# A ring of four PSUM banks for the scores and three for the transposes, in place of five and two, in an attention kernel on one core

**Profiler page.** The page is one execution under the profiler, slowest core; times in us unless marked ns, Lnnn a source line. Parts: engine busy times, 40 slices in busy tenths (PEclk is TensorE's granted clock), DMA queues, the critical chain, the costliest instruction groups (busy, mean ns, idle before and its releaser), DMA issues. The chain is left out here.

```text
span 1100.6 us, 18765 instructions
## 1 busy us (share of the span) xinstructions
PE 1024.3 (93%) x6579; PEld 852.9 (77%) x6579; DVE 764.3 (69%) x2350; ACT 597.7 (54%) x1096; POOL 305.0 (28%) x312
## 2 busy tenths in 40 slices
PE   4899899998999999999899999899999999989853
PEld 3677677787888888887799889788888888869842
DVE  6767656567777777777488720677777777747787
ACT  6642322446666666666335532566666666652366
POOL 1000000005444444443032100344444444421304
PEclk9899999999999999999999999999999999999985
DMA  6042410568512122113203346441211211320403
GB/s 147 24 159 79 118 45 25 114 159 188 113 38 62 39 47 53 39 34 107 106 1 123 95 115 131 123 94 38 62 38 39 62 38 39 113 87 1 95 3 94
DMA packets 50758, 84.98 MB, mean 77 GB/s; under 512 B 15230, under 2 KB 33506, under 8 KB 50412
## 3 DMA queue, kind: packets, MB, share of 16 engines
q1 hardware_dynamic: 50668, 83.82, 30.7%
HBM read 36.50 MB, written 21.61 MB: 53 GB/s over the span
## 5 line engine op out<-in xcount | busy, mean ns | idle before, releaser
L1274 POOL TENSOR_SCALAR probs<-probs,mass_inv 125x1250 f32<-125x1250 f32 x160 | 211.1, 1319 | 343.1 <-DVE mass_inv L1401 343.1
L1392 DVE CUSTOM_DVE_ANT_0 probs<-banks,scores_bias 125x416 f32<-125x416 f32 (+1 forms) x480 | 267.2, 582 | 45.9 <-PE banks L1294 41.5
L1294 PE MATMUL banks<-k_stack,q_stack 128*125 128x416 f32 (+1 forms) x960 | 294.6, 392 | 2.1 <-DVEq L1379 2.1
L1308 PE MATMUL banks<-ident,probs 125*125 125x125 f32 x1600 | 258.6, 276 | 8.1 <-DVE probs_t L1383 5.9
L1308 PEld LDWEIGHTS banks<-ident,probs 125*125 125x125 f32 x1600 | 240.4, 187 | 32.0 <-issue 22.3
L1362 ACT ACTIVATE probs<-probs,neg_peak 125x1250 f32<-125x1250 f32 x160 | 213.4, 1334 | 54.4 <-DVE neg_peak L1415 54.4
L1349 ACT ACTIVATE probs_t<-banks 125x500 f32<-125x500 f32 x320 | 152.6, 478 | 107.7 <-PE banks L1308 107.7
L1323 PE MATMUL banks<-probs_t,v_pair 125*64 125x250 f32 x1600 | 186.2, 379 | 0.9 <-ACT probs_t L1349 0.9
L1294 PEld LDWEIGHTS banks<-k_stack,q_stack 128*125 128x125 f32 x960 | 143.8, 188 | 30.4 <-issue 16.3
L1323 PEld LDWEIGHTS banks<-probs_t,v_pair 125*64 125x64 f32 x1600 | 107.5, 136 | 54.2 <-ACT probs_t L1349 1.3
L1383 DVE COPY probs_t<-banks 125x500 f32<-125x500 f32 x160 | 108.1, 676 | 54.5 <-PE banks L1308 54.5
(11 more groups left out here) (256 smaller groups left out, 1409.3 us busy)
## 6 DMA issues: line engine op xcount, KB each, us to landing
q_stack<-q_split SPq DMA_DIRECT2D x160, 125.0 KB, 2.3
scores_bias<-edge_bias SPq DMA_DIRECT2D x8, 1171.9 KB
edge_bias<-bias_row SPq DMA_DIRECT2D x10, 585.9 KB
k_stack<-k_lo SPq DMA_DIRECT2D x16, 312.5 KB, 4.4
resid<-residual SPq DMA_DIRECT2D x2, 2500.0 KB, 9.8
values<-v_stage SPq DMA_DIRECT2D x2, 1680.0 KB
residual<-t SPq DMA_DIRECT2D x4, 625.0 KB, 3.0
xs<-in_x SPq DMA_DIRECT2D x5, 480.0 KB
```

The source lines that it names most:

```text
L1274: nc.gpsimd.tensor_scalar(probs[:, u % 4, :], probs[:, u % 4, :], mass_inv[:, u % 4:u % 4 + 1], 1.0, ALU.mult, ALU.mult).then_inc(att["pro ...
L1294: mm = nc.tensor.matmul(pb[0:NT, t % 5, 0:sn], q_stack[:, n % 2, half, part, tile * NT:(tile + 1) * NT], k_stack[:, head * N + s0:head * N ...
L1308: mm = nc.tensor.transpose(pb[0:NT, 5 + t % 2, j * NT:(j + 1) * NT], probs[:, u % 4, (j0 + j) * NT:(j0 + j + 1) * NT], ident[0:NT, 0:NT])
L1392: nc.vector.tensor_tensor_reduce(out=probs[:, slot % 4, s0:s0 + sn], in0=pb[0:NT, t % 5, 0:sn], in1=scores_bias[:, (n % GROUPS) * GROUP + ...
```

**Old kernel.**

| | before |
|---|---|
| median of 3 runs | 1103.1 us (1102.02 to 1103.13) |
| profiled execution | 1102.37 us, of which the span from the first to the last instruction is 1100.6 us |
| TensorE busy in the span | 1024.3 us (93%) |
| VectorE, ScalarE, GpSimd busy | 764.3, 597.7, 305.0 us |
| mean granted TensorE clock | 0.978 of full speed |
| attention of the two layers | from about 243 to 533 us and from about 694 to 984 us |

**Reference program.**

```
for l in range(L):                                   # L = 2 layers, H = 8 heads of DH = 64
    q = ((x @ Wq[l].T + bq[l]) * scaling).reshape(n, H, DH)
    k = (x @ Wk[l].T).reshape(n, H, DH)
    v = (x @ Wv[l].T).reshape(n, H, DH)
    scores = jnp.einsum('ehd,ehd->eh', q[tgt], k[srcidx])
    m = segment_max(scores, tgt)
    p = jnp.exp(scores - m[tgt])
    s = segment_sum(p, tgt)
    w = p / (s[tgt] + 1e-16)
    agg = segment_sum(w[:, :, None] * v[srcidx], tgt)
    attn = agg.reshape(n, D) @ Wo[l].T + bo[l]
    x = _batchnorm(x + attn, ...)
    x = _batchnorm(x + relu(x @ W1.T + b1) @ W2.T + b2, ...)
```

**Patch.** The scores get a ring of four banks (t % 4, banks 0 to 3), the transposes one of three (4 + t % 3, banks 4 to 6). As a unit has three groups, each group then always has the same bank, copied out by the same engine. The initial credit of `s_free` goes from 5 to 4, and with it the counts in `stacked` and at the end of the layer. The core of the diff:

```diff
-                         pb[0:NT, 5 + (3 * u + i) % 2, 0:jn * NT].rearrange("p (j n) -> p j n", j=jn))
+                         pb[0:NT, 4 + i, 0:jn * NT].rearrange("p (j n) -> p j n", j=jn))
...
-                sp.wait_ge(att["s_free"], 5 + 12 * (n - 1))
+                sp.wait_ge(att["s_free"], 4 + 12 * (n - 1))
...
                         pe.wait_ge(att["s_free"], t + 1)
                         for part in range(2):
-                            mm = nc.tensor.matmul(pb[0:NT, t % 5, 0:sn],
+                            mm = nc.tensor.matmul(pb[0:NT, t % 4, 0:sn],
...
                         (j0, jn), t = PARTS[i], 3 * u + i
-                        if t >= 2:
-                            e = part_engine[(t - 2) % 3]
-                            pe.wait_ge(att[f"t_free{e}"], freed(e, t - 1))
+                        if t >= 3:
+                            e = part_engine[i]
+                            pe.wait_ge(att[f"t_free{e}"], freed(e, t - 2))
                         for j in range(jn):
-                            mm = nc.tensor.transpose(pb[0:NT, 5 + t % 2, j * NT:(j + 1) * NT],
+                            mm = nc.tensor.transpose(pb[0:NT, 4 + t % 3, j * NT:(j + 1) * NT],
...
-                    dve.sem_inc(att["s_free"], 5)
+                    dve.sem_inc(att["s_free"], 4)
...
-                            out=probs[:, slot % 4, s0:s0 + sn], in0=pb[0:NT, t % 5, 0:sn],
+                            out=probs[:, slot % 4, s0:s0 + sn], in0=pb[0:NT, t % 4, 0:sn],
...
-                            dve.wait_ge(att["s_free"], 5 + 3 * slot + 3)
+                            dve.wait_ge(att["s_free"], 4 + 3 * slot + 3)
```

More of the change, by code:

```diff
@@ L1263, in _ @@
                     sp.dma_start(resid[:, :, :], res_d).then_inc(oph["res"], 16)
-                    sp.wait_ge(att["s_free"], 5 + 3 * UNITS)
+                    sp.wait_ge(att["s_free"], 4 + 3 * UNITS)
                     sp.dma_start(wo_nat[:, :, :], weight(gnn["Wo"], DC)[:, ds(layer * DC, DC), :]).then_inc(oph["wo"], 16)
```

**Forecast.** TensorE was taken to bound attention, so only pauses between its instructions could be won. Steady pairs 1.4, starts 0.1 and drains 1.7 us sum to 3.2 us, forecasting a median of 1099.9 us, range 1096.5 to 1102.8.

**Effect.** Run time stayed within half a per cent, down by 0.35%.

| | before | after |
|---|---|---|
| median of 6 runs each | 1102.63 us | 1098.63 us (1098.16 to 1099.49) |
| ratio of the runs | | 0.9965, interval 0.9952 to 0.9978 |
| profiled execution's span | 1100.6 us | 1096.3 us |
| TensorE busy in the span | 1024.3 us | 1020.5 us |

The change makes the kernel 0.35% faster, 4.0 us on the medians, against 3.2 us forecast. That is beyond the 0.2% that can be told. The clearest view is where the profiled execution spends its time between a few marks on TensorE. A mark is the first weight load of a slot's scores, and at the end of the drain the last weight load of the values.

A forecast was written before the change was run, and what follows sets the result against it.

The forecast's parts named there:

- the pause before the odd slot's transposes: Odd slot's first transposes: 0.21 us waiting for VectorE's copy to empty one of two banks; a third bank removes it.
- The list of waits: Weight-load pauses over the kernel: 84 before the transposes, 22.3 us; 77 before the scores, 30.3 us, put to values.
- the rival of the bigger gain: Odd slot's third score finds its bank free: 0.12 us a pair, 10.2 us in all, 1092.9 us; chance 0.10.
- Gain of 0.12 us a pair if nothing else held: Steady pair of slots: without the transposes' pause the next score comes 0.12 us earlier, all else equal.
- The 0.38 us behind the values: Pause before a pair's first score: fixed cost of going from values to a full-width load; it stays.
- The new wait: Odd slot's third score waits for VectorE's chunk 1 of the even slot; load at 516.62 not 516.64, 0.02 us better.
- the lower of the two bounds: Release to held score's load: 0.05 us taken, from one one-semaphore wait at the loop's start; upper bound 0.11 us.
- The start: First seven slots of each layer: VectorE and ScalarE set the pace, TensorE has slack; estimated gain 0.05 us a layer.
- The drain: End of each layer, no scores left: the transposes' third bank brings the last values batches forward, 0.84 us a layer.
- The clock: Granted clock stays 1.00 through both loops; rival: it swings, 5 pairs of 70 add 33 us, 1133 us, chance 0.02.
- The dearer release: Held third score: 0.11 us from release to load makes pairs 7.08 us, 1104.1 us in all; slower, chance 0.09.
- no change that can be told: Release costs 0.01 to 0.03 us more than 0.05, only loop ends pay: 1101.3 to 1103.4 us, chance 0.23.

The follow-up runs named there:

- the score ring alone: Kernel before with only the score ring cut from five banks to four, two kept for the transposes: ratio 0.9997, median 1101.45 us.
- VectorE's order alone: Kernel before, five and two banks, with VectorE scoring chunk 1 before the former unit's inverse: 1097.09 us, ratio 0.9957.
- the order that frees the third score too: Changed kernel with VectorE scoring chunk 1 before the former unit's inverse: 1086.42 us, ratio 0.9873.
- three banks: Changed kernel with a score ring of three banks in place of four: 1159.51 us, ratio 1.0517.
- both kernels with three score banks: Changed kernel with three score banks in place of four: 1159.51 us; the same with VectorE scoring chunk 1 before the inverse: 1097.75 us.

**Why the prediction was right, point by point.**

- *What bounds the kernel, and what the pause before the odd slot's transposes is.* Right. It went with the third bank (0.31 us in place of 0.51), and neither the score ring alone nor VectorE's order alone moves it.
- *The list of waits.* Two of its readings were loose. Of the 22.3 us at the transposes only 14.7 lie in the pairs (72 pauses of 0.205 us); 5.4 are in the starts and 2.1 in the drains. Of the 30.3 us at the scores, 72 pauses of 0.375 us stand behind values, 27.0 us in all; the other five are in slots 0 to 7. The forecast did not use either total, but the rival of the bigger gain cited the 22.3 us.
- *Gain of 0.12 us a pair if nothing else held.* Nearly right: 7.036 without, 6.925 with the order that frees the third score too, 0.111 us.
- *The 0.38 us behind the values is a fixed cost.* Right: it stands in every kernel run here, 0.374 to 0.376 us each time.
- *The new wait, its place and its release.* Right: the third score of the odd slot, 0.05 us behind VectorE's accumulator read, the lower of the two bounds, in every pair (0.053 to 0.055). The choice of that bound rested on one place of the trace before, and it was that choice that set the sign of the steady term. The pair came to 7.013 us for the 7.02 worked out. From slot 8 to 78 that is 0.79 and 0.78 us, 1.6 us for the 1.4 of the sum, as the gain is 0.022 us a pair and not 0.020.
- *The start.* The size was right (0.05 us each), the picture incomplete. The four-bank ring also holds eight scores in slots 0 to 7 of a layer, 4.7 us in all, the longest the third score of slot 2 for 1.5 us; the prediction did not name them. Holds there need not cost: with four score banks alone the third score of slot 2 is held as long, and the start is 23.39 and 23.37 us, as before. VectorE and ScalarE set the pace there, as VectorE's order alone shortens it. That such holds can cost was seen with three banks.
- *The drain.* Right: 0.88 us a layer for 0.84. The groups stand 1.44 and 2.96 us behind the drain's first (519.27 and 520.79 against 517.83), where the prediction had 1.45 and 2.96. The 0.04 us over come from the last step: the last batches start 0.07 us behind the end of VectorE's copy, where 0.11 was added.
- *The sum.* 3.4 us in attention for 3.2. The medians differ by 4.0, with an interval of 2.4 to 5.3 (0.9978 and 0.9952 of 1102.63). The kernel before, run again beside the experiments, had medians of 1101.55 to 1101.58, which would make it 2.9. So the medians bear out about 3 to 4 us, and the trace alone tells 3.4 from 3.2. The median itself was forecast at 1099.9 and came to 1098.63: 0.8 us of that is the gain, 0.5 the kernel before, which had been taken at 1103.1 and measured 1102.63.
- *The clock.* It stays at 1.00 through both loops after the change, with the new pause in them. Neither the pause of 0.08 us in each pair nor the one of 0.81 us with three banks lowers it (there the first layer's window from 249 to 525 us shows 1.00 too):

```profile
249.00:525.00 276.00, 273.70 (x2024) 230.42 (x2022) 208.79 (x782) 182.81 (x337) 122.56 (x115) 1.00 0.31 76
705.00:978.00 273.00, 270.35 (x2010) 227.02 (x2012) 203.49 (x760) 178.21 (x327) 118.83 (x111) 1.00 0.27 65
```

These windows are the changed kernel's, columns as in the earlier trace rows. The rule of the Trainium skill on cycling through PSUM banks ("TensorE: Matmul & The Clock Gate", "A second HAM failure mode: psum-queue depth-cycling") did not come to bear in any ring tried here: the granted clock is 1.00 in the attention windows of every kernel run.

What fell of the rivals: the bigger gain needed the chain to end 0.1 us earlier by itself; it ends 3.91 us into the pair in both kernels, and only another order of VectorE moves it. The dearer release did not happen. The case of "no change that can be told" needed 0.01 us more at the release; it was the nearest.

**What to carry to other kernels.**

A ring's length is worth what the release is late for, no more. Find for each held bank which instruction frees it and what that one waits for: the fourth score bank was worth 0.81 us a pair or 0.12, depending on one move on the engine that frees it. When a wait goes, look at the next instruction with a ring of its own before counting the gain: here 0.11 us a pair came free and 0.09 were taken again by a wait that was hidden before, and moving one release off the loop gave them back. With what it won at the start, that one move was worth 12 us (1098.63 to 1086.42 on the medians, 1.1%), three times the change studied here. Where a load is longer than the distance between loads, a short pause does not show as idle time; measure it by starts.

**What the runs showed of the hardware.**

A held score, whose weight load waits for one semaphore, starts 0.053 to 0.056 us after the end of VectorE's accumulator read, in every steady pair of the three kernels that hold one (four score banks with three for the transposes, and both kernels with three score banks). The transposes that wait for two semaphores start 0.114 to 0.117 us after the end of VectorE's copy, in every steady pair of the four kernels with two transpose banks. By the prediction's sum, 0.11 us at the score would have turned the gain of the pair into a loss; no run shows such a pair.

The head of the program, the same instructions in every kernel, took from 241.8 to 245.9 us in the profiled executions. It goes with the clock granted in it. In all nine executions, from 16 to 45 us the four with a head of 241.8 to 242.0 us show 1.00, the four with 243.0 to 243.5 us show 0.94, and the one with 245.9 us shows 0.88. In the window from 16 to 45 us, columns as in the earlier trace rows, the kernel before, whose head was 242.99 us, shows

```profile
16.00:45.00 29.00, 26.41 (x135) 18.34 (x135) 23.95 (x56) 20.99 (x43) 0.00 (x0) 0.94 0.24 53
```

the changed kernel, with 242.00 us,

```profile
16.00:45.00 29.00, 25.76 (x141) 17.78 (x141) 24.71 (x58) 21.20 (x44) 0.00 (x0) 1.00 0.24 53
```

and the one with four score banks alone, with 245.87 us,

```profile
16.00:45.00 29.00, 26.41 (x127) 18.04 (x127) 22.80 (x53) 20.91 (x42) 0.00 (x0) 0.88 0.22 47
```

TensorE's steady work begins at about 15 us. So 1.0 of the 4.3 us between the two profiled spans is this, and not the change; why one execution gets the full clock earlier than another stays open. It is also why spans of single executions were not compared here, but the distances between marks, which repeat within 0.05 us.
